# Expert subtractions on VectorE alone, and a routing stage spread over four row buffers

**Profiler page.** The page is one execution under the profiler, slowest core; times in us unless marked ns, Lnnn a source line. Parts: engine busy times, 40 slices in busy tenths (PEclk is TensorE's granted clock), DMA queues, the critical chain, the costliest instruction groups (busy, mean ns, idle before and its releaser), DMA issues. The chain is left out here.

```text
span 3113.4 us, 63741 instructions
## 1 busy us (share of the span) xinstructions
PE 2644.1 (85%) x16384; PEld 1411.9 (45%) x16384; DVE 2278.2 (73%) x5241; ACT 1720.8 (55%) x3557; POOL 812.4 (26%) x673
## 2 busy tenths in 40 slices
PE   6867999999999999999999999845656688888880
PEld 5751333333333333333333333235555577777770
DVE  6988988887988888897888888037666566666662
ACT  3650467766776667676667677821211365555550
POOL 2223111111100000000000000015454477777773
PEclk8995799999999999999999999966666699999995
DMA  4886544554421022012202200044443244444437
GB/s 150 285 270 178 177 157 154 185 178 154 162 88 56 21 70 67 31 44 68 67 14 65 67 13 9 15 148 150 153 156 119 77 72 76 73 70 71 70 58 234
DMA packets 229815, 332.45 MB, mean 107 GB/s; under 512 B 27472, under 2 KB 170064, under 8 KB 229456
## 3 DMA queue, kind: packets, MB, share of 16 engines
q1 hardware_dynamic: 165184, 200.83, 20.8%
q0 software_dynamic: 47376, 110.68, 13.6%
q10 hardware_dynamic: 16896, 16.78, 1.7%
HBM read 140.23 MB, written 187.20 MB: 105 GB/s over the span
## 5 line engine op out<-in xcount | busy, mean ns | idle before, releaser
L735 ACT ACTIVATE probs<-ps 128x512 f32<-128x512 f32 (+3 forms) x2560 | 1174.2, 540 | 614.1 <-PE ps L829 368.3
L764 DVE TENSOR_REDUCE early<-ps 128x1 f32<-128x512 f32 x1536 | 1004.9, 686 | 131.3 <-PE ps L807 111.9
L807 PE MATMUL ps<-ks,qs 96*128 96x512 bf16 (+3 forms) x2560 | 888.7, 365 | 57.8 <-POOL ks L698 30.6
L825 PE MATMUL ps<-qs,ks 99*128 99x512 bf16 (+3 forms) x2560 | 833.2, 352 | 29.6 <-ACT probs L735 18.6
L842 PE MATMUL ps<-probs,vs 128*32 128x512 f32 (+3 forms) x5120 | 602.0, 542 | 0.0
L760 DVE CUSTOM_DVE_ANT_0 junk<-ps,causal 128x128 bf16<-128x128 f32 (+3 forms) x1024 | 487.2, 484 | 78.1 <-PE ps L807 66.3
L807 PEld LDWEIGHTS ps<-ks,qs 96*128 96x128 bf16 x2560 | 248.1, 98 | 641.8 <-DVE early L764 227.4
L825 PEld LDWEIGHTS ps<-qs,ks 99*128 99x128 bf16 x2560 | 247.1, 98 | 329.4 <-ACT probs L735 196.3
L1030 POOL MEMSET w_raw<- 128x2048 f32 x1 | 1.8, 1809 | 1178.5 <-POOLq L619 1178.5
L1562 DVE TENSOR_TENSOR hid<-relu 128x512 f32<-128x512 f32 x156 | 175.9, 1135 | 165.8 <-ACT relu L1504 165.7
L1437 POOL DMA_INDIRECT acc<-y,to x156 | 267.0, 1711 | 48.2 <-issue 43.5
(11 more groups left out here) (178 smaller groups left out, 3397.4 us busy)
## 6 DMA issues: line engine op xcount, KB each, us to landing
rows_out<-empty POOLq DMA_DIRECT2D x129, 544.0 KB, 3.4
xg<-rows_out SPq DMA_DIRECT2D x39, 544.0 KB, 3.7
v_ones<-vt SPq DMA_DIRECT2D x16, 1024.0 KB, 6.0
vs<-v_ones SPq DMA_DIRECT2D x16, 1024.0 KB, 6.1
contexts<-ctx_out SPq DMA_DIRECT2D x64, 256.0 KB
q_parts<-parts SPq DMA_DIRECT2D x32, 384.0 KB, 3.8
k_parts<-parts SPq DMA_DIRECT2D x32, 384.0 KB, 4.3
qs<-q_parts SPq DMA_DIRECT2D x64, 192.0 KB, 3.1
```

Of the source, the lines that this page charges most:

```text
L735: nc.scalar.activation(probs[u % PB][:, h, q0:TB], bank(n % SB)[:, q0:TB], ACT.Exp, scale=SCALE).then_inc(exp_done[p], 1)
L764: nc.vector.tensor_reduce(early[:, h, t, k0 // CW:k0 // CW + 1], tile, AX.X, ALU.max).then_inc(max_done[p], 1)
L807: mm = nc.tensor.matmul(bank(4 + c % MS * (CW // 512), CW // 512)[:, m0:m0 + n], qs[p][0:STACK, h, t * P:(t + 1) * P], ks[p][0:STACK, h, k ...
L825: mm = nc.tensor.matmul(bank(n % SB)[:, q0:TB], ks[p][:, h, kt * P:(kt + 1) * P], qs[p][:, h, j * TB + q0:(j + 1) * TB], start=True, stop= ...
```

**Timings so far.**

- median time, 3 runs: 3122.78 us
- profiled execution: its own time, span of the trace: 3114.99 us, 3113.4 us
- mean granted TensorE clock over the span: 0.902
- TensorE, VectorE, ScalarE, GpSimd busy in the span: 85%, 73%, 55%, 26%
- 2200 to 2300 us (`dispatch`): TensorE, VectorE, GpSimd busy: 66.6, 63.9, 48.8 us
- 2200 to 2300 us: granted clock: 0.62
- 2700 to 3000 us (`experts`): TensorE, VectorE, GpSimd busy: 258.5, 190.7, 227.2 us
- 2700 to 3000 us: granted clock: 0.94
- normalising product L1131 in `dispatch`, mean of one: 1166 ns

**Reference program.**

```python
h = _layernorm(x, axis=-1) * (1 + ca) + sa
x = x + ga * attention(h, W_qkv, W_o)
h = _layernorm(x, axis=-1) * (1 + cb) + sb
probs = jax.nn.sigmoid(h @ router_w.T)
topw, sel = jax.lax.top_k(probs, 2)
topw = topw / (topw.sum(-1, keepdims=True) + 1e-20)
onehot = sel[:, :, None] == jnp.arange(8)[None, None, :]
combine = jnp.sum(topw[:, :, None] * onehot, axis=1)
y = jnp.square(jax.nn.relu(jnp.einsum('td,edw->tew', h, W1e)))
out = x + gb * jnp.einsum('ted,te->td', jnp.einsum('tew,ewd->ted', y, W2e), combine)
```

**Patch.** In `experts`, `w2_low` and every `low_part` are done by VectorE. In `dispatch`, the row buffers become four, VectorE divides by the gate, and the engines take the blocks in another order: normalisation and projection one block ahead, reciprocals two ahead, ranks one behind, places two behind. The projection gets two pairs of banks, and the counts use one matmul for several columns of blocks.

```diff
+RB = 4
-        row = [sb(f"row{p}", [P, TT, ROW]) for p in range(2)]
+        row = [sb(f"row{k}", [P, TT, ROW]) for k in range(RB)]
...
(GpSimd of dispatch; over_gate goes to VectorE with the same operands)
-                for n in range(NBLK):
-                    name_tokens(n)
-                    over_gate(n)
-                    if n >= 1:
-                        send(n - 1)
-                send(NBLK - 1)
+                name_tokens(0)
+                name_tokens(1)
+                for n in range(NBLK):
+                    if n + 2 < NBLK:
+                        name_tokens(n + 2)
+                    send(n)
...
(VectorE of dispatch)
                 invert(0)
+                invert(1)
+                normalise_contexts(0)
                 for n in range(NBLK):
+                    if n + 2 < NBLK:
+                        invert(n + 2)
                     if n + 1 < NBLK:
-                        invert(n + 1)
-                    normalise_contexts(n)
-                    if n:
-                        choose(n - 1)
+                        normalise_contexts(n + 1)
+                    if n >= 2:
+                        put(n - 2)
                     gate_attention(n)
                     residual(n)
                     statistics(n)
+                    over_gate(n)
+                    modulate(n)
                     if n:
-                        put(n - 1)
-                    modulate(n)
+                        choose(n - 1)
+                put(NBLK - 2)
                 choose(NBLK - 1)
                 put(NBLK - 1)
...
(TensorE of dispatch)
-                        for s in range(t + 1, TT + 1):
-                            mm = nc.tensor.matmul(m[:, s * E:(s + 1) * E], ones[:, :], c[:, t, :], start=False,
-                                                  stop=(t == TT - 1), skip_group_check=True)
+                        mm = nc.tensor.matmul(m[:, (t + 1) * E:(TT + 1) * E], ones[:, :],
+                                              c[:, t:t + 1, :].to_broadcast([P, TT - t, E]), start=False,
+                                              stop=(t == TT - 1), skip_group_check=True)
...
+                project(0)
                 for n in range(NBLK):
-                    project(n)
+                    if n + 1 < NBLK:
+                        project(n + 1)
+                    transposes(n)
                     if n:
                         count(n - 1)
-                    transposes(n)
                     route(n)
                 count(NBLK - 1)
...
(experts; w2_low goes to VectorE with the same operands)
-                e = expert(0)
-                tails(0, e)
-                w2_low(0, e)
+                tails(0, expert(0))
                 for i in range(NT):
                     if i + 1 < NT:
-                        e = expert(i + 1)
-                        tails(i + 1, e)
-                        w2_low(i + 1, e)
-                    low_part(pool, nc.gpsimd, FW * i + POOL_F)
+                        tails(i + 1, expert(i + 1))
                     if i:
                         add(i - 1)
...
                 for q in range(NQ):
                     i, f = divmod(q, FW)
                     square(q)
-                    if q and (q - 1) % FW != POOL_F:
-                        low_part(dve, nc.vector, q - 1)
+                    if q:
+                        low_part(q - 1)
                     if f == 0 and i + 1 < NT:
-                        w1_low(i + 1, expert(i + 1))
+                        e = expert(i + 1)
+                        w1_low(i + 1, e)
                     if f == 1 and i + 1 < NT:
                         low_rows(i + 1)
+                    if f == 2 and i + 1 < NT:
+                        w2_low(i + 1, e)
```

More of the change, by code:

```diff
@@ L71 @@
 FW = W // P
-POOL_F = 2
 ROW = D + 2 * E
@@ L1045, in _ @@
                 nc.gpsimd.iota(tile_i[:, :], [[1, NT]], 0, 0).then_inc(masks, 1)
[L1046 to L1058, removed]
+                for k in range(RB):
+                    nc.gpsimd.memset(row[k][:, :, D + E:ROW], 0.0).then_inc(masks, 1)
                 def name_tokens(n):
@@ L1062, in name_tokens @@
                     if n == 0:
[L1063 to L1066, removed]
+                        pool.wait_ge(masks, 10 + RB)
+                    if n >= RB:
+                        pool.wait_ge(sent[p], 128 * (n // 2 - 1))
+                    nc.gpsimd.tensor_copy(row[n % RB][:, :, D + E:D + E + 1].bitcast(I32),
                                           token[:, n * TT:(n + 1) * TT].unsqueeze(2)).then_inc(token_done, 1)
@@ L1077, in send @@
                                 rows_out[:, :], bass.IndirectOffsetOnAxis(ap=place[p][:, c, t:t + 1], axis=0),
-                                row[p][:, t, :], None).then_inc(sent[p], 16)
+                                row[n % RB][:, t, :], None).then_inc(sent[p], 16)
+                name_tokens(0)
+                name_tokens(1)
                 for n in range(NBLK):
-                    name_tokens(n)
-                    over_gate(n)
-                    if n >= 1:
-                        send(n - 1)
-                send(NBLK - 1)
+                    if n + 2 < NBLK:
+                        name_tokens(n + 2)
+                    send(n)
                 for p in range(2):
@@ L1102, in _ @@
                         act.wait_ge(r_steps, RS * (n - 1))
-                    nc.scalar.activation(gate_e[p][:, :, :], bank(2 + p)[:, 0:TT * E].rearrange("p (t e) -> p t e", e=E),
+                    nc.scalar.activation(gate_e[p][:, :, :], bank(4)[:, p * TT * E:(p + 1) * TT * E].rearrange("p (t e) -> p t e", e=E),
                                          ACT.Exp, scale=-1.0).then_inc(r_exp, 1)
@@ L1139, in gate_attention @@
                         ts = slice(2 * half, 2 * half + 2)
-                        nc.vector.tensor_tensor(gated[:, ts, :], bank(6 + half).rearrange("p (t d) -> p t d", d=D),
+                        nc.vector.tensor_tensor(gated[:, ts, :], bank(4 * (n % 2) + 2 + half).rearrange("p (t d) -> p t d", d=D),
                                                 gates[:, n // BPB, 0:D].unsqueeze(1).to_broadcast([P, 2, D]),
@@ L1175, in modulate, with over_gate @@
                     dve.wait_ge(rstd_done, n + 1)
-                    if n >= 2:
-                        dve.wait_ge(sent[p], 128 * (n // 2))
+                    if n >= RB:
+                        dve.wait_ge(sent[p], 128 * (n // 2 - 1))
                     for t in range(TT):
                         dve.wait_ge(centred_done, TT * n + t + 1)
-                        nc.vector.scalar_tensor_tensor(out=row[p][:, t, 0:D], in0=centred[:, t, :],
+                        nc.vector.scalar_tensor_tensor(out=row[n % RB][:, t, 0:D], in0=centred[:, t, :],
                                                        scalar=rstd[:, t:t + 1], in1=mod_rows[:, b, 0, :],
                                                        op0=ALU.mult, op1=ALU.add).then_inc(h2_done, 1)
+                def over_gate(n):
+                    p = n % 2
+                    dve.wait_ge(res_done, TT * (n + 1))
+                    if n == 0:
+                        dve.wait_ge(mod_steps, 2)
+                    if n >= 2:
+                        dve.wait_ge(over_out[p], 16 * (n // 2))
+                    nc.vector.tensor_tensor(over[p][:, :, :], xres[p][:, :, :],
+                                            gate_inv[:, n // BPB, :].unsqueeze(1).to_broadcast([P, TT, D]),
+                                            ALU.mult).then_inc(over_done, 1)
                 def linked(n, step, ins):
@@ L1212, in choose @@
                     linked(n, 11, nc.vector.reciprocal(top_sum[:, :], top_sum[:, :]))
-                    linked(n, 12, nc.vector.tensor_tensor(row[p][:, :, D:D + E], top[:, :, :],
+                    linked(n, 12, nc.vector.tensor_tensor(row[n % RB][:, :, D:D + E], top[:, :, :],
                                                           top_sum[:, :].unsqueeze(2).to_broadcast([P, TT, E]),
@@ L1220, in put @@
                     dve.wait_ge(used_done, n + 2)
-                    m = bank(4 + p)[:, 0:TT * E].rearrange("p (t e) -> p t e", e=E)
+                    m = bank(5)[:, 0:TT * E].rearrange("p (t e) -> p t e", e=E)
                     linked(n, 13, nc.vector.tensor_tensor(slot[:, :, :], m,
                                                           used[:, :].unsqueeze(1).to_broadcast([P, TT, E]), ALU.add))
-                    nc.vector.tensor_tensor(used[:, :], used[:, :], bank(4 + p)[:, TT * E:(TT + 1) * E], ALU.add
+                    nc.vector.tensor_tensor(used[:, :], used[:, :], bank(5)[:, TT * E:(TT + 1) * E], ALU.add
                                             ).then_inc(used_done, 1)
@@ L1289, in _ @@
                 pe.wait_ge(mod_steps, 2 + B)
-                pe.wait_ge(masks, 12)
+                pe.wait_ge(masks, 10 + RB)
                 def project(n):
@@ L1294, in project @@
                     pe.wait_ge(ctx_norm, n + 1)
```

(53 more changed lines are left out.)

**Estimate beforehand.** The prediction took TensorE to bound the expert stage and a store-to-store loop through SyncE's loads and VectorE's work to bound the changed routing stage. It summed 3122.8 - 82 + 37 = 3078 us, range 3038 to 3112.

**Outcome.** Faster: a run takes 2.6% less time than it did.

The changed kernel takes 3040.46 us (4 runs, 3036.05 to 3041.17) against 3122.57 us before (4 runs, 3121.17 to 3123.34): a ratio of 0.9735, 95% interval [0.9718, 0.9751], so 82 us less.

What follows compares the result with a forecast made beforehand.

Steps and rivals of the forecast that it cites:

- a loss of 37 us in the routing stage: Routing stage: 13 blocks, each slower store to store and started one block behind, end about 37 us later than before.
- The wait of TensorE for the low part from GpSimd goes away: Expert stage: TensorE's whole wait for GpSimd's low part, 39.8 us between 2700 and 3000 us, 2.0 us per tile, disappears.
- VectorE can carry both subtractions, with about 9 us of work in a tile: Expert stage: subtractions take VectorE 0.68 and 1.2 us; its 9 us per tile stays below the 13 us TensorE needs.
- "TensorE bounds it" before: Expert stage of the kernel before: TensorE sets the pace, at 15.2 us a tile.
- 82 us, from 2.1 us a tile: Expert stage: removed waits plus a little for matmuls running long after them save 2.1 us times 39 tiles, 82 us.
- The routing stage becomes a ring of about 24 us: Routing stage: store, loads, inverses' write, sums' load and VectorE's work to the next store take 24 us, against 21.5 before.
- 13 rings of 24 instead of 21.5 us: Routing stage: 13 blocks at 24 us store to store instead of 21.5, part of the 37 us loss.
- the start one block behind: Routing stage: the pipelined blocks start one block behind, included in the 37 us loss.
- The correction from 25.8 to 24 us: Routing stage: store-to-store time summed to 25.8 us, taken as 24 for fewer scatters beside the loads.
- Slower, through a ring of 27 us and a new wait for VectorE: Routing blocks at 27 us add 39 us, half the expert wait returns, 41 us: about 3158 us; slower overall 0.06.
- much faster, through a ring near VectorE's 16.4 us: Routing stage: loads drain quickly, block time falls near VectorE's 16.4 us, kernel some 2970 us; no separate chance given.

**Why the prediction was right, and where its terms missed.**

The prediction was 3078 us, as a gain of 82 us in the expert stage and a loss of 37 us in the routing stage. The measured 3040 us lies 2.5 us inside its range (3038 to 3112), and that it lies inside is in part luck: the gain was 41 us larger than predicted and the loss 5.5 us larger, and with the loss as predicted the time would have been about 3036 us. The main cause of the measured outcome is that GpSimd's sequence no longer holds up TensorE in the expert stage: with both subtractions of the expert stage moved to VectorE and the routing stage left as it was, the kernel took 3001.3 us against 3124.7 us, 123 us less. With the new routing stage and the old expert stage it took 3167.2 us, 42.5 us more, so the routing half takes back a third.

- **The wait of TensorE for the low part from GpSimd goes away.** Right. TensorE stood 42.5 us in 300 us before and not at all after; a tile fell from 15.1 to 12.1 us.
- **VectorE can carry both subtractions, with about 9 us of work in a tile.** Right. They take it 0.69 and 1.22 us, and it is busy 215 of 300 us, 8.7 us a tile. Its instructions even grew shorter: the square of the hidden chunk had a mean of 1.14 us with GpSimd's products beside it and has 0.69 us without. The Trainium skill's page "GPSIMD Engine Reference", section 1 (Specifications), states that the two engines share their interfaces to SBUF and contend when VectorE has two SBUF inputs; the trace agrees, with 3.02 us for a VectorE product beside GpSimd's and 1.22 us for the same one alone.
- **"TensorE bounds it" before.** This step was wrong, and it cost the forecast nothing because both products left GpSimd at once. GpSimd's own sequence of a tile was as long as the tile: between 2700 and 3000 us, in 20 tiles, four accumulations with their gaps took 7.8 us a tile, the landing of the last 2.5, copies 0.6, the weight's low part 2.5 and the hidden one 1.8. That is 15.2 us, the whole period, with next to nothing left for waiting on another engine. The two single moves show it. With the hidden low part alone on VectorE the kernel took 3056.0 us and TensorE waited for the weight's low part instead; with the weight's low part alone on VectorE it took 3022.5 us. Only with both gone is GpSimd's sequence shorter than TensorE's 12.1 us; GpSimd then waits 33.9 us of 300 for results to add.
- **82 us, from 2.1 us a tile.** The term that was mis-sized, by 41 us. The traces split the 3.0 us that a tile lost as 2.1 us of standing (42.5 us in 20 tiles) and 0.8 us by which TensorE's own work became shorter: it was busy 257.5 us in 19.9 tiles, 12.95 us a tile, and is busy 12.13 us after. That fits the clock: the granted clock was 0.94 in that stretch, 37.5 us of 300 at half speed, and is 1.00 after. The prediction allowed 0.1 us for it. The rows of before at single microseconds show how it came: after a wait of 4.0 us TensorE ran at 1.2 GHz until about 2835 us, some 3 us into its work, then again at 2.4 GHz. The Trainium skill's page "TensorE: Matmul & The Clock Gate", section "HAM oscillation — how this bites in real kernels", tells of this pattern, a wait after which each burst of matmuls starts at the low clock. The trace agrees in part: the clock is 0.50 and 1.00 on either side, but that happened about ten times in 20 tiles and not in each. Times 39 tiles the 3.0 us make some 115 us, near the 114 us between the traces. The medians say 123 us; the other 9 us are about the distance of the profiled execution of before from the median, which no trace explains. No run changed the clock alone, so its share is worked out and not shown by an experiment.
- **The routing stage becomes a ring of about 24 us.** Right in kind and in size: 24.0 us in the block that was read, 24.3 us on average, against 21.9 us before, and a loss of 42.5 us by itself against the 37 us predicted. Of the 37 us, 13 rings of 24 instead of 21.5 us make 32.5, and the rest, for the start one block behind, came from no row; it was larger. The last store came 40 us later than before: 14 us had gone by the second store, 29 us in the next twelve blocks, and the last two gave 3 us back. With SyncE told to write and spread the inverses ahead of the block's own loads, and nothing else altered, a block took 21.6 us and the whole kernel 3001.8 us. That is the time of the new expert stage with the old routing stage (3001.3 us), so even with its ring loosened the deeper pipeline gained nothing. The correction from 25.8 to 24 us was right in its sum and wrong in its reason: it was put down to fewer scatters beside the loads, but from the store to the request for the sums took 11.7 us in that block and 9.8 to 13.0 over the stage, no less than the 11.0 to 12.2 before. What was shorter was the landing of the sums (3.9 us instead of 4.7, at most 4.5) and VectorE's stretch behind it (8.4 us instead of 9.3; one small operation there takes 0.17 us where it took 0.82 beside GpSimd's division).
- **Slower, through a ring of 27 us and a new wait for VectorE; or much faster, through a ring near VectorE's 16.4 us.** Neither came. TensorE has no wait for VectorE in the expert stage, and the ring stayed at 24.3 us on average, far from VectorE's own 16.4 us.

**What to carry to other kernels.**

An engine with 77% busy time can still set the pace: add to its instructions the gaps, and the landings that its order makes it wait for, and compare the sum with the period. A wait that is taken off TensorE is worth more than its own length where the granted clock shows drops behind it, so price it by the clock of the stretch too. When a loop is pipelined deeper, follow each new early use (here the reciprocal two blocks ahead) back through the order of the queue that feeds it; the loads must be asked for as early as they are used, or the old order turns into the new bound. And measure the deeper pipeline against the plain loop once its ring is loosened: here the two took the same time (3001.8 and 3001.3 us).

**What the runs showed of the hardware.**

- A standstill of TensorE of 4.0 us was followed by half clock for some 3 us of work. From 2600 to 2900 us of the kernel before, ten of eleven waits of 2.3 to 4.2 us had a stretch at half clock behind them, and none of nine waits of 1.3 us or less. With the hidden low part alone on VectorE, 20 waits of 0.8 to 1.9 us in 300 us were followed by no half clock, and one of 4.1 us was, so the granted clock was 0.99.
- An indirect DMA that accumulates 128 rows kept GpSimd 1.6 to 1.8 us on average in the kernels here. One that scatters 128 rows took 1.04 us before, 1.04 us with either half of the change alone and 1.15 us with both, for a reason that no run shows. VectorE's products beside the accumulations were not stretched (0.69 us), only those beside GpSimd's own products.
- A write of 32 KB, issued behind a store of 512 KB and loads of 1 MB on the same queue, kept its issuer from the next step until 7.0 to 8.7 us after its issue had ended, over twelve blocks. Issued directly behind the store, it did so until 2.7 us after in most blocks (3.8 us in one).
